# Gated expert rows: stored and combined later, or added to the token sums as they leave the expert

## What was changed

`expert_results` goes. Two DRAM tensors of token sums, one for each layer, take its place. The first is filled at the start with a DRAM copy of the input, the second with the sums after attention, stored chunk by chunk. The gates are stored in DRAM and gathered for each chunk's slots with two further indirect DMAs; ScalarE multiplies the result by the gate as it leaves the bank, and GpSimd scatters the rows with `compute_op=ALU.add`. Each such scatter waits until the one before it has landed. Attention loads the sums back into `x`. In the second layer the first seven experts' sums are copied in bulk to the output while the eighth expert runs; the eighth expert's token rows are gathered from the sums, VectorE adds the gated result, and plain scatters write the rows over the copy.

```diff
+            sp.wait_ge(slot_stored[b] ...)          # experts(0) has been added
+            for c in range(CH):
+                sp.dma_start(x[:, CT * c:CT * (c + 1), :], sums_v[0][c]).then_inc(x_back[c], 16)
...
+            for c in range(CH):
+                sp.wait_ge(att_added, c + 1)
+                sp.dma_start(sums_v[1][c], x[:, CT * c:CT * (c + 1), :]).then_inc(sums_stored, 16)
...
-            for c in range(CH):
-                sp.wait_ge(combined, T + DVE_TILES * (c + 1))
-                sp.wait_ge(pool_combined, c + 1)
-                sp.dma_start(out_v[c], x[:, CT * c:CT * (c + 1), :]).then_inc(out_stored, 16)
-                if c + 4 < CH:
-                    load_results(1, c + 4)
+            for b in range(2):
+                last = LAYER_CHUNKS + LAYER_CHUNKS - CPE
+                sp.wait_ge(slot_stored[b], 32 * ((last + 1 - b) // 2) + 32)
+            sp.dma_start(out_flat.rearrange("(a r) d -> a (r d)", a=4 * P),
+                         sums[1][0:TOKENS, :].rearrange("(a r) d -> a (r d)", a=4 * P)).then_inc(out_copied, 16)
...
+                def store_slots(i, q, sl):
+                    if sl == 0:
+                        pool.wait_ge(cur_ready, i * 6 + copies[0])
+                        pool.wait_ge(result_copied, i * PAIR + (layer * LAYER_CHUNKS + q + 2 + 1))
+                        pool.wait_ge(slot_stored[(q + 1) % 2], ...)
+                    else:
+                        pool.wait_ge(slot_stored[q % 2], ... + 16)
+                    pool.sem_inc(pool_step, 1)
+                    n = q % CPE * SL + sl
+                    nc.gpsimd.indirect_dma_start(
+                        out=sums[layer], out_offset=bass.IndirectOffsetOnAxis(ap=cur_out[:, q // CPE, n:n + 1], axis=0),
+                        in_=slot_out[q % 2][:, sl, :], in_offset=None, compute_op=ALU.add).then_inc(slot_stored[q % 2], 16)
...
                 def pair(i, last):
                     for q in range(PAIR):
...
+                        if final and j < 3:
+                            for n in range(2 * j, min(2 * j + 2, CPE)):
+                                load_final(CPE + n)
+                        if final:
+                            store_final(q)
+                        else:
+                            store_slots(i, q, 0)
                         if not (last and q + 4 >= PAIR):
                             load_slots(i, q + 4)
                         if j < PIECES and not (last and b == 1):
                             split(1 - b, i * 2 + (layer * E + b + 1), j)
-                        store_slots(i, q)
+                        if not final:
+                            store_slots(i, q, 1)
+                        if not (last and q + 2 >= PAIR):
+                            load_gates(i, q + 2)
...
-            part = K * TOKENS // 4
-            for n in range(4):
-                pool.dma_start(results[n * part:(n + 1) * part, :]..., zeros...)
+            part = TOKENS // 2
+            for n in range(2):
+                pool.dma_start(sums[0][n * part:(n + 1) * part, :]..., x_flat[n * part:(n + 1) * part, :]...)
...
-                        nc.scalar.copy(slot_out[q % 2], bank[4 + q % 2][:].rearrange("p (s d) -> p s d", s=SL)).then_inc(result_copied, 1)
+                        act_e.wait_ge(gate_loaded[q % 2], ...)
+                        for sl in range(SL):
+                            ins = nc.scalar.activation(slot_out[q % 2][:, sl, :], bank[4 + q % 2][:, sl * D:(sl + 1) * D],
+                                                       ACT.Identity, scale=slot_gate[:, q % 2, sl:sl + 1])
+                        ins.then_inc(result_copied, 1)
...
+                def final(q):
+                    dve.wait_ge(second_done, LAYER_STEPS * 2 - (PAIR - q - 1) * FT)
+                    dve.wait_ge(gate_loaded[q % 2], 32 * ((2 * LAYER_CHUNKS - PAIR + q) // 2 + 1))
+                    dve.wait_ge(final_loaded[q - CPE], 16 * SL)
+                    for sl in range(SL):
+                        ins = nc.vector.scalar_tensor_tensor(
+                            final_rows(q - CPE)[:, sl, :], bank[4 + q % 2][:, sl * D:(sl + 1) * D], slot_gate[:, q % 2, sl:sl + 1],
+                            final_rows(q - CPE)[:, sl, :], ALU.mult, ALU.add)
+                    ins.then_inc(final_done, 1)
```

More of the change, by code:

```diff
@@ L50 @@
 MARKS = 3
-DVE_TILES = 3
 EPS = 1e-5
@@ L66, in macaron_kernel @@
     xnorm = nc.dram_tensor("normed_tokens", (TOKENS, D), F32, kind="Internal").ap()
-    results = nc.dram_tensor("expert_results", (K * TOKENS, D), F32, kind="Internal").ap()
+    sums = [nc.dram_tensor(f"token_sums{n}", (TOKENS + P, D), F32, kind="Internal").ap() for n in range(2)]
+    gates_d = [nc.dram_tensor(f"token_gates{n}", (P * K * T, 1), F32, kind="Internal").ap() for n in range(2)]
+    x_flat = x_in.rearrange("b l d -> (b l) d")
+    out_flat = out.rearrange("b l d -> (b l) d")
     xnorm_v = xnorm.rearrange("(c t p) d -> c p t d", t=CT, p=P)
-    results_v = results.rearrange("(k c t p) d -> k c p t d", k=K, t=CT, p=P)
+    sums_v = [a[0:TOKENS, :].rearrange("(c t p) d -> c p t d", t=CT, p=P) for a in sums]
     with ExitStack() as ctx:
@@ L173, in macaron_kernel @@
         cur_ready, pool_step = sem("cur_ready"), sem("pool_step")
+        gates_ready, gates_stored = sem("gates_ready"), sem("gates_stored")
+        gate_loaded = [sem(f"gate_loaded{b}") for b in range(2)]
+        x_back = [sem(f"x_back{c}") for c in range(CH)]
+        sums_stored = sem("sums_stored")
+        out_copied, final_done = sem("out_copied"), sem("final_done")
+        final_loaded = [sem(f"final_loaded{j}") for j in range(CPE)]
         keyT_psum, keyT_hi, keyT_ready, val_ready = sem("keyT_psum"), sem("keyT_hi"), sem("keyT_ready"), sem("val_ready")
@@ L197, in xn_slot, with final_rows @@
             return r % XN if r < CH else 2 + r % 2
[L199 to L208, removed]
+        def final_rows(j):
+            return xn[:].rearrange("p a t d -> p (a t) d")[:, SL * j:SL * (j + 1), :]
         def marks_count(layer, k):
@@ L243, in experts, with store_gates @@
                 pair(NPAIR - 1, True)
[L244 to L254, removed]
+            def store_gates(layer):
+                sp.wait_ge(gates_ready, layer + 1)
+                sp.dma_start(gates_d[layer].rearrange("(p n) a -> p (n a)", p=P),
+                             half_gate[:].rearrange("p k t -> p (k t)")).then_inc(gates_stored, 16)
             for r in range(CH):
@@ L260, in _ @@
                     load_weights(0)
+            store_gates(0)
             experts(0)
             sp.wait_ge(w_split, E * PIECES)
+            for b in range(2):
+                sp.wait_ge(slot_stored[b], 32 * (LAYER_CHUNKS // 2) + 32)
+            for c in range(CH):
+                sp.dma_start(x[:, CT * c:CT * (c + 1), :], sums_v[0][c]).then_inc(x_back[c], 16)
             load_weights(0)
[L264 to L270, removed]
-            experts(1)
-            for c in range(4):
-                load_results(1, c)
-            for c in range(CH):
-                sp.wait_ge(combined, T + DVE_TILES * (c + 1))
-                sp.wait_ge(pool_combined, c + 1)
-                sp.dma_start(out_v[c], x[:, CT * c:CT * (c + 1), :]).then_inc(out_stored, 16)
-                if c + 4 < CH:
-                    load_results(1, c + 4)
-            sp.wait_ge(out_stored, 16 * CH)
+            for c in range(CH):
+                sp.wait_ge(att_added, c + 1)
+                sp.dma_start(sums_v[1][c], x[:, CT * c:CT * (c + 1), :]).then_inc(sums_stored, 16)
+                store_xn(CH + c)
+            store_gates(1)
+            experts(1)
+            for b in range(2):
+                last = LAYER_CHUNKS + LAYER_CHUNKS - CPE
+                sp.wait_ge(slot_stored[b], 32 * ((last + 1 - b) // 2) + 32)
+            sp.dma_start(out_flat.rearrange("(a r) d -> a (r d)", a=4 * P),
+                         sums[1][0:TOKENS, :].rearrange("(a r) d -> a (r d)", a=4 * P)).then_inc(out_copied, 16)
+            sp.wait_ge(out_copied, 16)
+            sp.wait_ge(out_stored, 16 * SL * CPE)
         @block.gpsimd
@@ L351, in experts @@
             def experts(layer):
-                copies = [layer * 4 * NPAIR]
+                copies = [layer * 6 * NPAIR]
                 def copy_rows(cur, rows, b, e):
@@ L370, in load_slots, with load_gates @@
                             in_offset=bass.IndirectOffsetOnAxis(ap=cur_in[:, q // CPE % 2, n:n + 1], axis=0)).then_inc(slot_loaded[q % 2], 16)
-                def store_slots(i, q):
-                    pool.wait_ge(cur_ready, i * 4 + copies[0])
-                    pool.wait_ge(result_copied, i * PAIR + (layer * LAYER_CHUNKS + q + 2 + 1))
+                def load_gates(i, q):
+                    pool.wait_ge(cur_ready, i * 6 + copies[0])
                     pool.sem_inc(pool_step, 1)
@@ L379, in store_slots @@
                         nc.gpsimd.indirect_dma_start(
```

(97 more changed lines are left out.)

34 lines of the change are left out of this document (20 added, 14 removed).

## The computation

```python
x = x + 0.5 * _L0_ffn_ref(_layernorm(x), Wg, W_in, W_out)
x = x + _L0_attn_ref(_layernorm(x), key_param_tokens, value_param_tokens)
x = x + 0.5 * _L0_ffn_ref(_layernorm(x), Wg, W_in, W_out)

# _L0_ffn_ref, E = 8 experts, K = 2 per token, C = 1280 slots an expert
top_vals, top_idx = jax.lax.top_k(softmax(xf @ Wg), K)
loc = ...                      # place of this token among those that chose the same expert
keep = loc < C
gates = top_vals * keep
gates = gates / jnp.maximum(gates.sum(-1, keepdims=True), 1e-09)
inp = ...                      # token rows in (expert, slot) order
a, g = jnp.split(jnp.einsum('ech,ehf->ecf', inp, W_in), 2, axis=-1)
out_e = jnp.einsum('ecf,efh->ech', gelu(a) * g, W_out)
y = (gathered * gates[..., None]).sum(axis=1)     # each token's two rows of out_e, weighted
```

## Baseline

| | us |
|---|---|
| median of 3 runs | 1207.21 |
| lowest and highest | 1204.74 and 1207.67 |
| span of the profiled execution | 1206.0 |
| busy: PE | 1030.5 (85%) |
| busy: DVE | 842.2 (70%) |
| busy: POOL (GpSimd) | 618.2 (51%) |
| busy: ACT | 466.1 (39%) |
| PE in the stretch 800 to 1000 us | 200.00 of 200.00 |
| PE in the stretch 500 to 530 us | 10.79 of 30.00 |
| PE in the stretch 1165 to 1206 us | 0.00 of 41.00 |

### One profiled run, no edit

One profiled execution on the slowest core, in us unless ns is written; L12 is line 12 of the kernel. 1 busy time (PEld: TensorE's weight loads), 2 busy tenths in 40 slices (PEclk: granted clock), 3 DMA queues, 4 the chain that ended last, 5 costly groups with the idle time before them and its releaser, 6 DMA issues.

```text
span 1206.0 us, 21864 instructions
## 1 busy us (share of the span) xinstructions
PE 1030.5 (85%) x7922; PEld 995.6 (83%) x7922; DVE 842.2 (70%) x2108; ACT 466.1 (39%) x940; POOL 618.2 (51%) x607
## 2 busy tenths in 40 slices
PE   4655999999899999369999998369999999999950
PEld 3644999999899999358998897269999999999950
DVE  4887767578477775358788855758768768768538
ACT  4432333233233332056777775233333333333212
POOL 3444556466366563125455543446566556556323
PEclk9955999999899999779999999569999999999985
DMA  9722133132231311421120100212331232322129
GB/s 344 283 69 72 49 103 114 39 99 60 87 109 49 105 58 36 138 68 36 62 73 24 36 19 18 71 40 59 105 104 49 94 109 57 108 81 60 41 74 344
DMA packets 66502, 107.00 MB, mean 89 GB/s; under 512 B 8330, under 2 KB 51340, under 8 KB 66416
## 3 DMA queue, kind: packets, MB, share of 16 engines
q1 hardware_dynamic: 48944, 60.83, 15.2%
q0 software_dynamic: 17472, 45.00, 12.5%
HBM read 69.21 MB, written 41.94 MB: 92 GB/s over the span
## 4 chain that ended last, share of the span: by engine, by line
PE 72%; DVE 8%; issue 4%; DMA 2%; POOL 2%; ACT 2%; SPq 0%; DVEq 0%; POOLq 0%; ACTq 0%
PE bank L544 39%; PE bank L557 19%; PE bank L627 5%; PE bank L638 4%; PE bank L526 3%; DVE x L1035 3%; DVE w_hl L1108 1%; DMA io<-expert_results 1%; POOL oh_code L340 1%; PE bank L489 1%; DMA xn<-expert_results 1%; DVE w_hl L1083 1%; POOL w_hl L348 1%; DVE stats L870 1%; ACT xn L701 1%
## 5 line engine op out<-in xcount | busy, mean ns | idle before, releaser
L544 PE MATMUL bank<-xT,w_hl 128*128 128x256 f32 x3840 | 527.2, 288 | 12.0 <-issue 9.0
L544 PEld LDWEIGHTS bank<-xT,w_hl 128*128 128x128 f32 x3840 | 490.5, 195 | 13.1 <-issue 9.4
L746 ACT ACTIVATE act<-bank 128x256 f32<-128x256 f32 x320 | 122.9, 384 | 501.2 <-PE bank L544 501.2
L557 PE MATMUL bank<-w_hl,m_ring 128*128 128x256 f32 x1920 | 283.5, 284 | 1.8 <-issue 1.2
L368 POOL DMA_INDIRECT io<-normed_tokens,cur_in x160 | 157.0, 981 | 245.1 <-PE bank L526 192.4
L1011 DVE TENSOR_TENSOR act<-act,bank 128x256 f32<-128x256 f32 x320 | 133.4, 417 | 201.4 <-ACT act L746 201.4
L1015 DVE TENSOR_TENSOR m_ring<-act,m_ring 128x256 fp32r<-128x256 f32 x320 | 255.4, 798 | 10.9
L557 PEld LDWEIGHTS bank<-w_hl,m_ring 128*128 128x128 f32 x1920 | 254.2, 193 | 2.7 <-issue 1.8
L379 POOL DMA_INDIRECT expert_results<-io,cur_out x160 | 164.2, 1026 | 92.3 <-issue 92.3
L450 POOL TENSOR_TENSOR sqsum<-sqsum,sq 128x512 f32<-128x512 f32 x56 | 77.1, 1377 | 90.3 <-ACT sq L829 90.2
L348 POOL TENSOR_TENSOR w_hl<-w_raw,w_hl 128x768 fp32r<-128x768 f32 x64 | 119.2, 1865 | 0.6
(11 more groups left out here) (125 smaller groups left out, 890.8 us busy)
## 6 DMA issues: line engine op xcount, KB each, us to landing
w_raw<-in_L_ffn_W_in SPq DMA_DIRECT2D x16, 1024.0 KB, 5.2
io<-expert_results SPq DMA_DIRECT2D x24, 512.0 KB, 5.3
expert_results<-sqsum POOLq DMA_DIRECT2D x4, 2048.0 KB, 17.5
normed_tokens<-xn SPq DMA_DIRECT2D x16, 512.0 KB, 3.5
w_raw<-in_L_ffn_W_out SPq DMA_DIRECT2D x16, 512.0 KB, 7.0
x<-in_L_attn_inputs SPq DMA_DIRECT2D x8, 512.0 KB, 7.6
xn<-expert_results SPq DMA_DIRECT2D x8, 512.0 KB, 8.2
out_x<-x SPq DMA_DIRECT2D x8, 512.0 KB, 7.5
```

What stands on the lines that cost most here:

```text
L544: mm = nc.tensor.matmul(bank[s % 4][:, half * SW:(half + 1) * SW], w_in_hl[:, (q // CPE) % 2, a, kt, f0:f0 + P], xT[:, q % 2, c, kt, 0:SW] ...
L557: mm = nc.tensor.matmul(bank[4 + q % 2][:, sl * D:(sl + 1) * D], m_ring[:, s % 4, a, sl * P:(sl + 1) * P], w_out_hl[:, q // CPE, c, ft, :] ...
L746: nc.scalar.activation(m_act[:, s % 4, :], bank[s % 4][:, 0:SW], ACT.Gelu).then_inc(gelu_done, 1)
```

## Forecast, written ahead of the run

It took POOL's chunk, with its chain of adding scatters, to exceed TensorE's 9.06 us in the expert layers: 1207 + 60 lost - 48 saved = 1219, plus 3 us of stall: 1222 us, range 1166 to 1285.

## Measured

The edit cost 13.8% of the run time.

The changed kernel takes 1372.71 us (median of 4 runs, 1371.93 to 1373.21), the kernel before 1205.97 us in the same session (1202.46 to 1207.67). The ratio is 1.138, 95% interval 1.135 to 1.140: 167 us slower. The profiled execution has a span of 1370.9 us, against 1206.0.

A forecast was written before the change was run, and what follows sets the result against it.

The forecast's parts named there:

- The saving at the end: After TensorE's last long wait, from 1160.75: one VectorE addition, two scatters and a landing remain, about 7 us; 35 us go.
- the 3.07 us of "issue" at 1160.75: At the kernel's end: taken as TensorE's last long wait, beginning at 1160.75, in a span of 1206.0 us.
- The saving around attention: At the entry to attention: combining steps of 1.68 us and less and double loads leave the chain, about 11 us saved.
- at the start: At the kernel's start: the smaller fill gives perhaps 2 us.
- A chunk is then near 9.9 us, 0.85 us over TensorE, in some 72 chunks: 60 us lost.: In the expert layers: POOL's work and chained adding scatters bring a chunk over TensorE's 9.06 us, 60 us lost.
- An adding scatter was counted at a plain one's 1.0 us of GpSimd: In an expert layer's chunk: six indirect DMAs, adding scatters included, hold POOL about 1.0 us each, with gaps of 0.30.
- The landing was estimated 0.6 us longer: In the scatter chain: the addition adds 0.6 us to a plain landing; POOL loses about 1.2 us a chunk.
- The stall from the bulk copy: Some stall from the bulk copy held behind POOL's queue: 3 us.

## Looking back

### Why the prediction was wrong

It said 1222 us, range 1166 to 1285, slower with 0.54. The direction was right, at odds of 0.54 to 0.41 for faster, so little more than a toss; 1372.7 us lies 88 us above the range. The main cause of the measured outcome: GpSimd can no longer keep up with TensorE in the expert layers, because its adding scatters, each waiting for the landing of the one before, its gate gathers and its split of weights come to 10.9 to 11.6 us a chunk against TensorE's 9.06, and it hands over the next expert's weights behind scatters that wait for results. TensorE stops 14 times for 11.8 us each, 164.7 us in all. With the scatters made plain, the gathers left out and the split moved ahead, the same kernel took 1165.3 us.

- **The saving at the end, 35 us expected: right.** From TensorE's last product of an expert's first matrix to the end of the span it is 11.5 us instead of 45.6, 34.1 us less. One row was misread on the way: the 3.07 us of "issue" at 1160.75 were taken for a wait of TensorE. TensorE worked until 1163.10, with one gap of 0.28 us. The size of the saving didn't hang on it.
- **The saving around attention, 11 us, and at the start, 2 us: in part.** The stage between the expert layers fell by 5.0 us, the start by 1.3. TensorE stood still before attention for 25.4 us, where it had been 23.4 and was to become less. The chain of adding scatters is the reason: after the layer's last product GpSimd still began three, about 4.65 us apart, and the sums could be loaded back only 15.8 us after that product. With only the addition left out it was 7.8 us, and TensorE stood still for 17.3. What was saved was saved inside attention.
- **The step that failed: "A chunk is then near 9.9 us, 0.85 us over TensorE, in some 72 chunks: 60 us lost."** A chunk took 11.56 us (10.9 where GpSimd has no row numbers to copy) and an expert 60.0 us, and the two expert layers grew by 205 us. Its parts:
  - *An adding scatter was counted at a plain one's 1.0 us of GpSimd.* It takes 1.62. Leaving out only the addition brought it to 1.01 us and the whole kernel from 1372.7 to 1286.1 us.
  - *The landing was estimated 0.6 us longer.* It is 1.4 us longer than for the plain scatter in the same kernel (3.9 against 2.5). The prediction also counted the landing from the transfer's start instead of from the start of the issuing instruction, 1.3 us too late, and left out the 0.8 us that pass between a landing and the next scatter; the first error pulled the other way, the second took back part of it.
  - *GpSimd's work was summed over a chunk and averaged over an expert.* What decides is which work lies in which gap between the chained scatters. With the gathers removed alone, 162 us of work went and the time fell by only 33 us, since they lay inside a landing, and most of the 33 us come by estimate from a copy of row numbers that had stood behind them; with the split moved ahead first, their removal was worth 100 us (1327.3 to 1227.4). In the changed kernel the split is in the gap that has no wait, the gathers in the one that has.
  - *The split's new place was overlooked.* In the kernel before it stood ahead of the chunk's scatters and their wait; now it is between them. Through it GpSimd's delay becomes a stop of TensorE, the stop holds back the last result of the expert, and GpSimd waits 4 to 5 us for that result. Moving the split ahead, with the same work, gave back 45 us (1372.7 to 1327.3): GpSimd's waits for such results fell from 77.1 to 3.9 us, although its scatter then ran into a landing of 7.55 us beside the load of weights, and TensorE still stopped 14 times, for 106.4 us in all.
- **The stall from the bulk copy, 3 us: too small.** The copy does stall the last expert, but by another path than GpSimd's queue: a gather of token rows took 13.25 us beside it, VectorE waited for it, and TensorE waited 13.5 us once for VectorE.

Counted from the other end, the kernel takes 1165.3 us without any of the three. Putting the gate gathers back costs 58 us, the addition 104 us more, and the split behind the wait 45 us more, which makes the measured 1372.7. In another order the shares differ (addition first 62, then gathers 100), because the two compete for the same gaps; the sum of both, 162 us, does not depend on the order.

The prediction had no row for the price of the addition. The Trainium skill, "Collectives: The Full Stack", section "The bandwidth ceiling: the fold count and why AG ≠ RS ≠ AR", says of the reduce step of a ring between cores, an add done inside the DMA engines, that it is slower for its two reads, with two read descriptors for each chunk where a copy has one. The traces here agree in part: with the addition the software queue has 35552 packets, without it 21152, so 96 more for each of the 150 scatters. The bytes are the same in both (66.41 MB read from HBM), so the second read itself is not seen here. Why the addition lands 1.4 us later stays open.

### What to carry to other kernels

Before DMAs are chained behind each other's landing, write down the gaps of the chain one by one: each is the longer of the landing with its restart (3.9 + 0.8 us here) and the work that the issuing engine does in it, small copies and their hand-over included, and the chain's period has to be under the pace of the engine that it feeds. Work that another engine waits for belongs ahead of the issuing engine's own waits; an in-order engine that prepares the next phase behind a wait for this phase's results turns its delay into a loop. The chain itself can't simply be dropped. The Trainium skill, "DMA: Bandwidth & Descriptors", section "Rules for kernel authors", warns that an accumulating DMA reads its destination and writes it later, that another write to the same bytes that lands in between is lost, and asks to wait for the earlier DMA's semaphore; no run here shows such a loss. But it may be longer than it has to be: a token's two choices are different experts, so the scatters of one expert go to different token rows, and only the spare rows of unused slots repeat. By the code, then, the sums would need a wait only at each change of expert. No run tried that.

### What the runs showed of the hardware

- An indirect DMA that adds holds GpSimd for 1.62 us, a plain one of the same rows for 1.01 us, and it lands 3.9 instead of 2.5 us after its issue begins.
- A gather of 128 single floats holds GpSimd as long as one of 128 rows of 1 KB: 0.99 against 1.00 us on average. The smaller transfer was no cheaper to issue.
- A scatter's landing grew from about 3.6 to 7.55 us when 1.5 MB of weights were loaded at the same moment, and a gather's to 13.25 us beside a bulk copy of 4 MB in DRAM; the median of the ten gathers of that kind is 2.9 us. Both large transfers were felt by the landings beside them.
- The granted clock follows the stops: its mean over the span is 0.877 in the changed kernel, 0.918 before, and 0.935 in the run of 1165.3 us. After an 11.9 us stop the first twelve products took 2.90 us at a granted clock of 0.50, the level of 1.2 GHz, instead of 1.44 us.
